# Graph-attention convolutions: TensorE adds twenty of the 42 weighted columns, and ScalarE copies in another order

**Trace summary.** One profiled execution on the slowest core, in us unless ns is written; L12 is line 12 of the kernel. 1 busy time (PEld: TensorE's weight loads), 2 busy tenths in 40 slices (PEclk: granted clock), 3 DMA queues, 4 the chain that ended last, 5 costly groups with the idle time before them and its releaser, 6 DMA issues. The chain is left out here.

```text
span 7309.6 us, 113854 instructions
## 1 busy us (share of the span) xinstructions
PE 2854.1 (39%) x28649; PEld 2367.7 (32%) x28650; DVE 4588.5 (63%) x10704; ACT 1481.8 (20%) x3863; POOL 3741.6 (51%) x4525
## 2 busy tenths in 40 slices
PE   4269933366777423443234433455300000001344
PEld 3248813355666323333234322344200000000122
DVE  9757545577888456775668756677545555554334
ACT  0123301111222212222122223344311111110000
POOL 0055415455444355554555545544467776664666
PEclk9999997677888666766667766666655555555677
DMA  0024304445455333344333443333322222222345
GB/s 23 10 71 107 102 22 132 123 129 135 121 120 123 79 75 79 86 81 73 80 80 81 85 71 71 77 74 72 52 51 57 59 56 57 54 57 63 76 98 92
DMA packets 311708, 576.70 MB, mean 79 GB/s; under 512 B 139230, under 2 KB 215499, under 8 KB 291539
## 3 DMA queue, kind: packets, MB, share of 16 engines
q0 software_dynamic: 113232, 255.82, 21.1%
q1 hardware_dynamic: 160354, 278.19, 12.4%
q10 hardware_dynamic: 38049, 41.86, 1.9%
HBM read 479.10 MB, written 29.32 MB: 70 GB/s over the span
## 5 line engine op out<-in xcount | busy, mean ns | idle before, releaser
L3057 PE MATMUL bank<-tab,oh 128*128 128x136 bf16 x11700 | 929.0, 255 | 638.4 <-PEq L3049 544.5
L3057 PEld LDWEIGHTS bank<-tab,oh 128*128 128x128 bf16 x11700 | 899.6, 115 | 698.4 <-issue 698.4
L1423 PE MATMUL bank<-ident,hid 128*128 128x128 f32 x125 | 55.8, 446 | 2431.0 <-PEq L1422 2388.6
L1423 PEld LDWEIGHTS bank<-ident,hid 128*128 128x128 f32 x125 | 22.8, 182 | 2477.7 <-issue 2477.7
L2794 POOL DMA_INDIRECT land_a<-table,idx_a x624 | 654.9, 1050 | 228.2 <-issue 166.1
L2814 POOL DMA_INDIRECT land_r<-table,idx_r x492 | 541.1, 1100 | 283.5 <-POOLq L2784 192.5
L2980 ACT ACTIVATE rows<-bank 128x408 f32<-128x408 f32 x936 | 399.5, 515 | 775.4 <-ACTq L2979 773.0
L2905 DVE TENSOR_TENSOR prod<-prod 128x128 f32<-128x128 f32 (+4 forms) x621 | 537.4, 865 | 14.6
L2891 DVE TENSOR_TENSOR prod<-rows,bank 128x5376 f32<-128x5376 f32 x75 | 431.6, 5755 | 53.0 <-DVEq L2890 53.0
L3316 PE MATMUL bank<-tab_l,oh_l 128*128 128x384 bf16 x1250 | 261.7, 380 | 386.3 <-PEq L3310 355.1
L2603 PE MATMUL bank<-tab_l,oh_l 128*128 128x128 bf16 x3846 | 360.4, 233 | 123.6 <-PEq L2566 121.7
(11 more groups left out here) (512 smaller groups left out, 8364.2 us busy)
## 6 DMA issues: line engine op xcount, KB each, us to landing
loc<-el_loc SPq DMA_DIRECT2D x78, 1088.0 KB
loc_l<-el_loc SPq DMA_DIRECT2D x52, 1088.0 KB
typ_l<-el_typ SPq DMA_DIRECT2D x52, 672.0 KB
rows_r<-land_r SPq DMA_DIRECT2D x246, 136.0 KB
landings_l<-landings_l SPq DMA_DIRECT2D x41, 784.0 KB
attr<-in_edge_attr ACTq DMA_DIRECT2D x75, 343.8 KB
land_a<-table,idx_a POOLq DMA_INDIRECT x936, 2.5
land_r<-table,idx_r POOLq DMA_INDIRECT x492, 3.6
```

Source lines behind the costliest of these rows:

```text
L3057: last = pe.matmul(got[g % full][:, (c - of[0]) * W1:(c - of[0] + 1) * W1], oh[:, o], tab[:, t, x], start=n == 0, stop=n == len(parts) - 1 ...
```

**Old kernel.**

| | before |
|---|---|
| time, median of 3 | 7308.65 us (7291.35 to 7308.94) |
| profiled execution: time, span | 7311.41 us, 7309.6 us |
| busy: TensorE, VectorE, ScalarE, GpSimd | 39%, 63%, 20%, 51% |
| stretch 2520 to 3430 us (first convolution): VectorE, TensorE, ScalarE busy | 630.15, 340.35, 225.05 us |
| stretch 3430 to 4340 us (second): the same | 620.65, 327.63, 219.05 us |
| stretch 4340 to 5240 us (third): the same | 612.33, 398.97, 346.56 us |
| granted clock of TensorE in the three stretches | 0.67, 0.67, 0.64 |

**Computes.**

```python
def gat_conv(x, src, dst, W, a_src, a_dst, b):
    n = x.shape[0]
    H, D = a_src.shape                       # 8 heads of 16
    h = (x @ W).reshape(n, H, D)
    e_src = jnp.sum(h * a_src, axis=-1)
    e_dst = jnp.sum(h * a_dst, axis=-1)
    e = jax.nn.leaky_relu(e_src[src] + e_dst[dst], NEG_SLOPE)
    m = jax.lax.stop_gradient(jax.ops.segment_max(e, dst, num_segments=n))
    w = jnp.exp(e - m[dst])
    denom = jax.ops.segment_sum(w, dst, num_segments=n)
    alpha = w / (denom[dst] + 1e-16)
    out = jax.ops.segment_sum(h[src] * alpha[:, :, None], dst, num_segments=n)
    return out.reshape(n, H * D) + b
...
h1 = gat_conv(x, src, dst, W1, a_src1, a_dst1, b1)
h2 = gat_conv(h1, src, dst, W2, a_src2, a_dst2, b2)
h3 = gat_conv(h2, src, dst, W2, a_src2, a_dst2, b2)
return jax.nn.log_softmax(h3, axis=1)
```

**Modification.**

- VectorE makes `prod` in three pieces, columns 0 to 9, 10 to 19 and 20 to 41. It adds only the last 22 by halving, and then adds two partial sums out of PSUM.
- TensorE adds columns 0 to 19 with ten f32 matmuls by the identity, two columns (256 numbers) at a time, into bank 4. It does so in `get_rows` of the next run, behind the first two of the 12 groups. Five banks instead of six are left for the groups.
- ScalarE copies the landed columns first, then seven groups, then takes the exponentials of the turns, then copies the last five groups and gives `rows_in`.

```diff
--- before.py
+++ after.py
@@ -43,8 +43,11 @@
 FIRST = 8
 MORE = 4
 PAIR = 2
+ROWS_AHEAD = 7
 WIDE = 3
 BANKC = 3
+SUMMED = 20
+SUMROW = 2
 
 
 class Chain:
@@ -2685,7 +2688,8 @@
             sc, sh = [bb(name, [P, MC + 1, HEADS]) for name in ("sc", "sh")]
             wt = ps_w[:, 0:(MC + 1) * HEADS].rearrange("p (s h) -> p s h", h=HEADS)
             sum_w = bb("sum_w", [P, HEADS])
-            got = ps_got if makes_features else ps_got + bank[2:5]
+            got = ps_got + bank[2:4]
+            ps_sums = bank[4][:, 0:SUMROW * D]
             full = len(got)
             sizes = [min(BANKC, NB - g) for g in range(0, NB, BANKC)]
             columns = [range(g, min(g + BANKC, PC)) for g in range(0, PC, BANKC)]
@@ -2872,9 +2876,10 @@
                             split_low(g)
                         dve.sem_inc(ch.semaphore, -ch.clear())
 
-                    def weigh(b, of, first, n, free, meanwhile=None, behind=None):
+                    def weigh(b, of, first, n, free, meanwhile=None, behind=None, summed=()):
 
                         now = sc[:, first:first + n]
+                        own_sums = summed[-1] if summed else 0
                         dve.tensor_tensor(now, of[:, :, D:W1], slots(blk(own1, b, W1, D + REC), n), ALU.add).then_inc(ch.semaphore, ch.one())
                         dve.wait_ge(ch.semaphore, ch.count)
                         dve.scalar_tensor_tensor(now, now, 0.2, now, ALU.mult, ALU.max).then_inc(ch.semaphore, ch.one())
@@ -2888,9 +2893,15 @@
                             meanwhile()
                         dve.wait_ge(s("exped"), 1)
                         dve.sem_inc(s("exped"), -1)
-                        dve.tensor_tensor(prod[:, 0:n].rearrange("p s (h d) -> p s h d", h=HEADS),
-                                          of[:, :, 0:D].rearrange("p s (h d) -> p s h d", h=HEADS),
-                                          wt[:, first:first + n].unsqueeze(3).broadcast_to([P, n, HEADS, HD]), ALU.mult).then_inc(s("rows_used"), 1)
+
+                        def products(c0, c1):
+                            return dve.tensor_tensor(prod[:, c0:c1].rearrange("p s (h d) -> p s h d", h=HEADS),
+                                                     of[:, c0:c1, 0:D].rearrange("p s (h d) -> p s h d", h=HEADS),
+                                                     wt[:, first + c0:first + c1].unsqueeze(3).broadcast_to([P, c1 - c0, HEADS, HD]), ALU.mult)
+
+                        for c0, c1 in zip((0,) + summed, summed):
+                            products(c0, c1).then_inc(s("products_ready"), 1)
+                        products(own_sums, n).then_inc(s("rows_used"), 1)
                         dve.tensor_reduce(sum_w[:], wt[:, first:first + n].rearrange("p s h -> p h s"), AX.X, ALU.add).then_inc(ch.semaphore, ch.one())
                         dve.tensor_tensor(heads(sum_c[:]), heads(sum_c[:]), wt[:, MC].unsqueeze(2).broadcast_to([P, HEADS, HD]), ALU.mult).then_inc(ch.semaphore, ch.one())
                         dve.tensor_tensor(den[:], den[:], wt[:, MC], ALU.mult).then_inc(ch.semaphore, ch.one())
@@ -2900,15 +2911,23 @@
                         dve.sem_inc(s(free), 1)
                         dve.wait_ge(ch.semaphore, ch.count)
                         dve.tensor_tensor(den[:], den[:], sum_w[:], ALU.add).then_inc(ch.semaphore, ch.one())
+                        left = prod[:, own_sums:n]
+                        n -= own_sums
                         while n > 1:
                             half = n // 2
-                            dve.tensor_tensor(prod[:, 0:half], prod[:, 0:half], prod[:, half:2 * half], ALU.add).then_inc(ch.semaphore, ch.one())
+                            dve.tensor_tensor(left[:, 0:half], left[:, 0:half], left[:, half:2 * half], ALU.add).then_inc(ch.semaphore, ch.one())
                             if n % 2:
-                                dve.tensor_tensor(sum_c[:], sum_c[:], prod[:, n - 1], ALU.add).then_inc(ch.semaphore, ch.one())
+                                dve.tensor_tensor(sum_c[:], sum_c[:], left[:, n - 1], ALU.add).then_inc(ch.semaphore, ch.one())
                             dve.wait_ge(ch.semaphore, ch.count)
                             n = half
-                        dve.tensor_tensor(sum_c[:], sum_c[:], prod[:, 0], ALU.add).then_inc(ch.semaphore, ch.one())
-                        dve.wait_ge(ch.semaphore, ch.count)
+                        dve.tensor_tensor(sum_c[:], sum_c[:], left[:, 0], ALU.add).then_inc(ch.semaphore, ch.one())
+                        dve.wait_ge(ch.semaphore, ch.count)
+                        if summed:
+                            dve.wait_ge(s("products_summed"), 1)
+                            dve.sem_inc(s("products_summed"), -1)
+                            for k in range(SUMROW):
+                                dve.tensor_tensor(sum_c[:], ps_sums[:, k * D:(k + 1) * D], sum_c[:], ALU.add).then_inc(ch.semaphore, ch.one())
+                                dve.wait_ge(ch.semaphore, ch.count)
                         dve.sem_inc(ch.semaphore, -ch.clear())
                         return loaded
 
@@ -2926,7 +2945,7 @@
                         with dve.Fori(r0, r1) as r:
                             dve.wait_ge(s("rows_in"), 1)
                             dve.sem_inc(s("rows_in"), -1)
-                            turns = weigh(b, rows[:], 0, MC, "rows_free", onehots, lambda: turns_of_overflow(dve, r))
+                            turns = weigh(b, rows[:], 0, MC, "rows_free", onehots, lambda: turns_of_overflow(dve, r), summed=(SUMMED // 2, SUMMED))
                             with dve.Fori(0, turns):
                                 dve.wait_ge(s("rows_r_in"), 1)
                                 dve.sem_inc(s("rows_r_in"), -1)
@@ -2968,24 +2987,40 @@
 
                     act.preload_act_table(ACT.Exp)
 
-                    def take_rows(of_pass=False):
+                    def take_group(g):
+                        m = len(columns[g])
+                        act.wait_ge(s(f"bank_full{g % full}"), 1)
+                        act.sem_inc(s(f"bank_full{g % full}"), -1)
+                        return act.activation(rows[:, g * BANKC:g * BANKC + m].rearrange("p s w -> p (s w)"), got[g % full][:, 0:m * W1], ACT.Copy)
+
+                    def take_first_rows(of_pass=False):
+                        for g in range(ROWS_AHEAD):
+                            if of_pass:
+                                act_split(act, g)
+                            take_group(g).then_inc(s(f"bank_free{g % full}"), 1)
+
+                    def take_last_rows(of_pass=False):
+                        last = len(columns) - 1
+                        for g in range(ROWS_AHEAD, last):
+                            if of_pass:
+                                act_split(act, g)
+                            take_group(g).then_inc(s(f"bank_free{g % full}"), 1)
+                        if of_pass:
+                            act_split(act, last)
+                        take_group(last).then_inc(s("act_chain"), 1)
+                        act.wait_ge(s("act_chain"), 1)
+                        act.sem_inc(s("act_chain"), -1)
+                        act.sem_inc(s(f"bank_free{last % full}"), 1)
+                        act.sem_inc(s("rows_in"), 1)
+
+                    def take_landed(r):
                         act.wait_ge(s("rows_free"), 1)
                         act.sem_inc(s("rows_free"), -1)
-                        for g, of in enumerate(columns):
-                            if of_pass:
-                                act_split(act, g)
-                            m = len(of)
-                            act.wait_ge(s(f"bank_full{g % full}"), 1)
-                            act.sem_inc(s(f"bank_full{g % full}"), -1)
-                            act.activation(rows[:, g * BANKC:g * BANKC + m].rearrange("p s w -> p (s w)"), got[g % full][:, 0:m * W1], ACT.Copy).then_inc(s(f"bank_free{g % full}"), 1)
-
-                    def take_landed(r):
                         act.wait_ge(s(f"got_a{number}"), r * (16 * FIRST) + 16 * FIRST)
                         act.activation(rows[:, PC:], land_a[:], ACT.Copy).then_inc(s("act_chain"), 1)
                         act.wait_ge(s("act_chain"), 1)
                         act.sem_inc(s("act_chain"), -1)
                         act.sem_inc(s("land_a_free"), 1)
-                        act.sem_inc(s("rows_in"), 1)
 
                     def exps(first):
                         act.wait_ge(s("shifted"), 1)
@@ -3005,10 +3040,11 @@
                         with act.Fori(r0, r1) as r:
                             exps(0)
                             turns = turns_of_overflow(act, r)
-                            take_rows()
                             take_landed(r + 1)
+                            take_first_rows()
                             with act.Fori(0, turns):
                                 exps(MC - MORE)
+                            take_last_rows()
                         if not first and late:
```

(15 more changed lines are left out.)

**Forecast.** VectorE was taken to bound runs of the first two convolutions, TensorE and ScalarE close beside it. 7308.65 - 80 (first two convolutions) + 10 (third) gave about 7238 us, range 7170 to 7315.

**After the run.** The kernel now needs 0.82% less time.

| | before | after |
|---|---|---|
| time, median of 8 | 7297.99 us (7291.35 to 7308.94) | 7240.34 us (7235.98 to 7243.02) |
| ratio | | 0.9918 (95% interval 0.9907 to 0.9929) |
| profiled execution: time, span | 7311.41 us, 7309.6 us | 7243.76 us, 7242.1 us |
| busy: TensorE, VectorE, ScalarE, GpSimd | 39%, 63%, 20%, 51% | 44%, 61%, 21%, 51% |

The change is 0.8% faster, 57.7 us by the medians. The profiled execution of before was one of its longer ones, so the two traces differ by 67.5 us; what follows divides these 67.5.

A forecast was written before the change was run, and what follows sets the result against it.

The forecast's parts named there:

- The main cause: First two convolutions: VectorE's own work sets a run's path; twenty columns fewer to halve save it net some 1.85 us a run.
- The clock: TensorE, strongest opposing case: f32 sums leave it at 1.2 GHz, 132 matmuls take 14.7 us instead of 8; about 7430 us.
- The loss of a few tenths by a late TensorE: First two convolutions, one-turn runs: TensorE ends at 4027 to 4029, the block's transpose is due at 4028.5; a few tenths lost.
- GpSimd had time to spare: GpSimd's gathers: taking landed rows first frees it sooner, but it had time to spare; no gain or loss was counted.
- The third convolution: ScalarE's block work behind the last five copies: one-turn runs lose about 1.2 us, others win some 0.6, together +10 us.
- -80: First two convolutions: total saving in us, from 50 runs at 1.6 us each.

**Why the forecast of 7238 us came out right.**

The time was 7240.3 us, and direction and size were right. Not all steps were, and that the time came out within 3 us is partly luck: errors of some 20 us each way cancelled. The forecast also started from 7308.65 us, the median of three runs of the kernel before; eight gave 7298.0, so the gain by the medians is 57.7 us, not 70. The two traces compared here differ by 67.5 us, since that of before is of one of its longer executions.

**The main cause holds.** VectorE's halving of 42 products bounded the runs. Moving twenty columns to TensorE was forecast to save VectorE 1.85 us a run and saved 1.93: from the start of the product to the finished sum 11.48 us instead of 13.41. The two cuts in the product cost 0.13 us (5.88 against 5.75) where 0.4 was forecast, the two additions from PSUM 0.79 (11.48 against 10.69 with them left out) where 0.66 was. But that is only half of the cause. With TensorE's sums alone, and ScalarE in its old order, the kernel took 7462.3 us, 164 slower than before; with ScalarE's order alone it took 7327.5 us, 30 slower; with both 7240.3 us, 58 faster. (The sums bring the cut product and five banks instead of six with them; these were not tried apart.) The sums move the end of TensorE's matmuls from 12.6 to 15.8 us behind the start of the product. In the old order the exponentials of the turn stand behind all copies, and so behind that end: VectorE waited 5.7 us for them instead of 0.6. The new order takes them after seven of twelve groups, and the wait is 0.63 us again. The forecast worked with the new order throughout and never said that the sums would lose without it.

**The clock: right.** The forecast feared that f32 sums would leave TensorE at 1.2 GHz. The windows of one run, five stretches from the first 16 matmuls to the last ones (us; busy of TensorE, its loads, VectorE, ScalarE, GpSimd; granted clock; DMA), say otherwise:

```profile
3979.30:3981.00 1.70, 1.70 (x16) 1.70 (x17) 1.70 (x2) 0.00 (x0) 0.90 (x3) 0.50 0.45 46
3981.30:3984.00 2.70, 2.70 (x9) 2.16 (x8) 2.70 (x2) 0.00 (x0) 1.60 (x4) 0.50 0.51 39
3984.00:3986.00 2.00, 2.00 (x11) 1.77 (x10) 1.97 (x6) 0.52 (x1) 1.70 (x2) 0.97 0.50 35
3986.00:3987.00 1.00, 1.00 (x6) 0.81 (x5) 1.00 (x2) 0.72 (x2) 0.99 (x2) 1.00 1.07 65
3987.10:3995.00 7.90, 7.90 (x133) 7.72 (x131) 5.12 (x17) 4.72 (x13) 2.12 (x4) 1.00 0.36 81
```

It was at 0.50 (1.2 GHz) until 3984, after 4.7 us of work, then near 1.00 (2.4 GHz) through the sums and the 132 matmuls, 60 ns each. The ten sums took 5.95 us where 6.5 to 8.5 were forecast, and TensorE ended at 15.75 us instead of 17 to 19. The loss of a few tenths by a late TensorE did not occur: it stood 3.4 to 3.6 us idle ahead of the block's transpose.

**What took 1.0 us of the 1.93 in runs with one turn: the step "GpSimd had time to spare" failed.** In the first two convolutions these 28 runs fell from 27.97 to 26.74 us, a gain of 1.2. VectorE's wait for the turn's rows grew by 0.98 (0.43 to 1.41 in the mean), and 0.28 came back in the stretch where it finishes the block (8.97 to 8.69 us). The forecast had allowed for a few tenths, but for a late TensorE. Behind VectorE lies a ring of other engines: GpSimd issues eight gathers for the next run and four for the turn; SyncE copies the turn's rows; only then does it load the next list, with which GpSimd begins again. After the change (start us, duration us, engine):

```profile
3965.72 0.34 SPq L2736 DMA_DIRECT2D run_idx<-el_ovf  x1
...
3967.81 0.18 POOL L2795 COPY idx_a<-run_idx 128x8 int32<-128x8 int32 x1 [3.80 <-POOLq L2794]
...
3979.72 0.19 POOL L2815 COPY idx_r<-run_now 128x2 int32 x1
...
3985.97 4.43 SPq L2752 DMA_DIRECT2D rows_r<-land_r  x2
...
3992.72 0.34 SPq L2736 DMA_DIRECT2D run_idx<-el_ovf  x1
```

From list to list it is 27.0 us here, and GpSimd's copy of the list follows its load at 2.1 us. In all runs of the first two convolutions it does so at 1.9 to 2.2 us, the least that occurs: nothing else is waited for. Before the change the same copy came 2.6 to 4.8 us behind the load in runs with one turn, 4.0 in this one, because `land_a` was free only when ScalarE had taken it last (4023.00 + 1.10, the copy at 4024.40):

```profile
4020.40 0.34 SPq L2732 DMA_DIRECT2D run_idx<-el_ovf  x1
...
4024.40 0.18 POOL L2791 COPY idx_a<-run_idx 128x8 int32<-128x8 int32 x1 [7.18 <-POOLq L2790]
```

Three experiments show that the ring sets these runs. With two of the eight gathers left out they fell from 26.74 to 25.74 us, and VectorE's wait from 1.41 to 0.39. The same cut in the kernel before took only 0.36 us from them (27.97 to 27.61). With VectorE's last two additions left out, 0.79 us less for VectorE, they stayed at 26.76, and the wait grew by 0.77.

**Runs with two and three turns** of the first two convolutions fell by 1.2 and 2.0 us, near the 1.85 by which VectorE was to get faster, but not by the forecast's mechanism alone. GpSimd's copy followed the list's load at 1.9 to 2.2 us there before the change too, and two gathers fewer took 1.7 us from the runs with two turns in the kernel before (36.5 to 34.8): the gathers already held these runs up. By which path VectorE's saving reached them was not tried.

**The starts of a pass were not in the sum.** "Landed columns first" holds at the start too, where ScalarE splits the table for TensorE. It waited 14.3 us for the gathers there, and the stretches between passes grew from 74.5 to 81.0 us. In return GpSimd gets `land_a` back early, and the first run of each pass, with five turns, fell by 7.4, 7.3 and 10.6 us. With the start alone put back the kernel took 7247.3 us (ratio 0.9929, 0.9913 to 0.9946), so the new start costs nothing in all and may be worth some 7 us (9 by the traces).

**The third convolution: the direction failed.** Forecast were +10 us, measured -11.1. Its runs with one turn did lose, 0.5 us each where 1.2 was forecast: ScalarE's block work now stands behind the last five copies, and these behind VectorE's turn scores. With the order alone these runs took 32.4 us, with the sums alone 33.7, before 31.4, with both 31.9. What turned the sign is the first run with its 10.6 us, which the forecast did not look at; the other runs give -0.5 us together, as those with two and three turns won what the others lost.

So the first two convolutions gave -75 where -80 was forecast, the starts and ends +19 where nothing was, and the third -11 where +10 was. The -75 too is helped by luck: 15 of it are the two first runs with five turns, and the other 46 runs gave some 60 where 74 were forecast, at 1.6 us each.

**What to carry to other kernels.**

When work moves to an engine that feeds copies, look at what stands behind those copies in the copying engine's order: the same sums cost 164 us in the old order and gained 58 in the new one. Before a saving is multiplied by the number of runs, add up the other rings (issue, landing, copy, next list): one of about 27 us behind a path of 28 took half of a saving of 1.9 us here. And an order that pays in the steady state is to be priced once more at the start of each pass.

**What the runs showed of the hardware.**

- Ten f32 matmuls of 256 numbers, two instructions each, took 5.95 us, in the run shown and in the mean of the 75 (446.6 us busy in all). The windows above hold 9 such instructions in 2.70 us at a granted clock of 0.50, and 11 in 2.00 us at 0.97. That is some 0.6 us a matmul at the lower level and 0.36 at the upper (an estimate from these counts). The clock rose to the upper level while TensorE ran nothing but these f32 matmuls.
- GpSimd's copy of a list of 68 numbers took 0.24 us beside VectorE's product, which reads SBUF and PSUM, and 1.51 us beside VectorE's halving, which reads SBUF twice. In the kernel before two such copies that began beside the first halving took 2.7 us, until it ended. Before (the product ran from 4010.08 to 4015.83) and after:

```profile
4014.32 0.24 POOL L2798 COPY run_now<-run_idx 128x68 int32<-128x68 int32 x1
```

```profile
3985.94 2.48 DVE L2918 TENSOR_TENSOR prod<-prod 128x1408 f32<-128x1408 f32 x2
...
3986.14 1.51 POOL L2802 COPY run_now<-run_idx 128x68 int32<-128x68 int32 x1
```

  The Trainium skill, "GPSIMD Engine Reference", Specifications, has GpSimd share its SBUF interfaces with VectorE, with contention when a VectorE instruction has two SBUF inputs. The trace agrees, with 1.51 us against 0.24. It cost nothing here, since GpSimd then waited 3.8 to 4.1 us for its next list.
